# The last stage of a two-layer transformer kernel: norms, feed-forward and store, from four blocks into one block over four groups of tiles

## What was changed

The calls of `norm_phase` for ln3, `ffn_phase` and `norm_phase` for ln4 become one block, `tail_phase`. Each of the three norms has its own statistics and two buffers of normed tiles and is worked through in groups of four tiles: "branch" is the norm of the delta stage's output, "input" that of the residual ahead of the feed-forward, "output" the last one. The last group of "output" is split in two, of two tiles each. GpSimd takes the roots group by group, in the order `ORDER`.

SyncE issues the six loads at the start of the block, the down weights last, with a semaphore of their own for gate and up. VectorE's stream has the dequantisation of the gate weights between the aggregation and the normalising of the first group of "branch", that of the up weights at the same place of "input", and that of the down weights behind it. The norms of the other groups stand between the hidden tiles of the bands. TensorE transposes four tiles at the start (`turn(0)`) and four more after each of the first three bands. The output tiles of a band are computed after the second hidden tile of the next band. Nothing is looped any more: all streams are written out. SyncE stores each group of "output" when it is added, five stores in all.

The diff, cut:

```diff
--- before.py
+++ after.py
@@ -938,93 +938,282 @@
                 dve.scalar_tensor_tensor(c.Y[:, t, :], back[1][:, t, :], top[:, t, 1:2], c.Y[:, t, :], ALU.mult, ALU.add)
 
 
-def ffn_phase(c, wg_dram, wu_dram, wd_dram, gs_dram, us_dram, ds_dram):
+def tail_phase(c, a, out_dram):
 
 
     nc = c.nc
-    NB, B = 4, T // 4
+    NB, TILES = 4, NT // 4
+    B = TILES * P
     ZERO_POINT = 128.0
+    ROUNDS = ("branch", "input", "output")
+    EARLY = 2
...
+        def unit(r, i):
+
+            if r == "output" and i >= NB - 1:
+                return TILES * (NB - 1) + 2 * (i - NB + 1), 2
+            return TILES * i, TILES
+
+        OUT_UNITS = NB + 1
+        ORDER = [("branch", 0), ("input", 0), ("branch", 1), ("input", 1)]
+        for b in range(1, NB):
+            ORDER += [("branch", b + 1)] * (b + 1 < NB) + [("output", b - 1)] + [("input", b + 1)] * (b + 1 < NB)
+        ORDER += [("output", NB - 1), ("output", NB)]
+        number = {x: i for i, x in enumerate(ORDER)}
+        added_no = {x: i for i, x in enumerate(x for x in ORDER if x[0] != "input")}
 
         @block.sync
         def _(sp):
-            for i, src in enumerate((wg_dram, wu_dram, wd_dram)):
-                sp.dma_start(wq[:, i, :], src).then_inc(s["ffn_in"], 16)
-            sp.dma_start(scale[:, 0, :], gs_dram).then_inc(s["ffn_in"], 16)
-            sp.dma_start(scale[:, 1, :], us_dram).then_inc(s["ffn_in"], 16)
-            sp.dma_start(out_scale[:, :], ds_dram.broadcast_to([P, D])).then_inc(s["ffn_in"], 16)
+            sp.dma_start(wq[:, 0, :], a["ffn_g"]).then_inc(s["g_in"], 16)
+            sp.dma_start(wq[:, 1, :], a["ffn_u"]).then_inc(s["u_in"], 16)
+            sp.dma_start(scale[:, 0, :], a["ffn_gs"]).then_inc(s["d_in"], 16)
+            sp.dma_start(scale[:, 1, :], a["ffn_us"]).then_inc(s["d_in"], 16)
+            sp.dma_start(out_scale[:, :], a["ffn_ds"].broadcast_to([P, D])).then_inc(s["d_in"], 16)
+            sp.dma_start(wq[:, 2, :], a["ffn_d"]).then_inc(s["d_in"], 16)
+            out = out_dram.rearrange("(t p) d -> p t d", p=P)
+            for i in range(OUT_UNITS):
+                t, n = unit("output", i)
+                sp.wait_ge(added, was["added"] + added_no["output", i] + 1)
+                sp.dma_start(out[:, t:t + n, :], c.X[:, t:t + n, :]).then_inc(stored, 16)
+            sp.wait_ge(stored, was["stored"] + 16 * OUT_UNITS)
 
+        @block.gpsimd
+        def _(pool):
+            pool.memset(mhalf[:, :], -0.5).then_inc(rstd_done, 1)
+            pool.wait_ge(rstd_done, was["rstd_done"] + 1)
+
+            def root(r, i):
+                t, n = unit(r, i)
+                k = number[r, i]
+                pool.wait_ge(var_done, was["var_done"] + k + 1)
+                pool.tensor_scalar(rstd[r][:, t:t + n], mv[r][:, t:t + n, 1], LN_EPS, None, ALU.add
+                                   ).then_inc(rstd_done, 1)
+                pool.wait_ge(rstd_done, was["rstd_done"] + 2 * k + 2)
+                pool.tensor_tensor(rstd[r][:, t:t + n], rstd[r][:, t:t + n], mhalf[:, 0:n], ALU.pow
+                                   ).then_inc(rstd_done, 1)
+
+            for r, i in ORDER:
+                root(r, i)
 
         @block.tensor
         def _(pe):
-            pe.sem_inc(s["hidden_done"], 2)
...
+            def turn(g):
+                pe.wait_ge(scaled, was["scaled"] + number["input", g] + 1)
+                for i in range(2 * g, 2 * g + 2):
+                    if i >= 2:
+                        pe.wait_ge(copied, was["copied"] + i - 1)
+                    for j in range(2):
+                        for k in range(KD):
+                            last = pe.transpose(tp[i % 2][:, j, k, :],
+                                                normed["input"][g % 2][:, 2 * (i % 2) + j, k * P:(k + 1) * P],
+                                                c.ident[:, :])
+                    last.then_inc(turned, 1)
 
+            def widen(b, m):
+                n = FT * b + m
+                if n == 0:
+                    pe.wait_ge(s["dequantised"], 2)
+                if m == 0:
+                    pe.wait_ge(copied, was["copied"] + 2 * b + 2)
+                if n >= 2:
+                    pe.wait_ge(s["hidden_done"], n - 1)
+                for weights, ps, done in ((wg, g_ps, "g_done"), (wu, u_ps, "u_done")):
+                    for k in range(KD):
+                        last = pe.matmul(ps[m % 2][:, :], weights[:, k, m * P:(m + 1) * P],
+                                         c.XT[:, k, b * B:(b + 1) * B], start=(k == 0), stop=(k == KD - 1))
+                    last.then_inc(s[done], 1)
+
+            def narrow(b, q):
+                n = TILES * b + q
+                if n == 0:
+                    pe.wait_ge(s["dequantised"], 3)
+                if n >= 2:
+                    pe.wait_ge(s["y_scaled"], n - 1)
+                for m in range(FT):
+                    if q == 0 and m >= FT - 2:
                         pe.wait_ge(s["hidden_done"], FT * b + m + 1)
+                    last = pe.matmul(y_ps[q % 2][:, 0:D], ht[b % 2][:, m, q * P:(q + 1) * P], wd[:, m, :],
+                                     start=(m == 0), stop=(m == FT - 1))
+                last.then_inc(s["y_done"], 1)
+
+            turn(0)
+            for b in range(NB):
+                for m in range(FT):
+                    widen(b, m)
+                    if b and m == EARLY - 1:
+                        for q in range(TILES):
+                            narrow(b - 1, q)
+                if b + 1 < NB:
+                    turn(b + 1)
+            for q in range(TILES):
+                narrow(NB - 1, q)
...
+            def copy(g):
+                for i in range(2 * g, 2 * g + 2):
+                    act.wait_ge(turned, was["turned"] + i + 1)
+                    act.activation(c.XT[:, :, 2 * i * P:(2 * i + 2) * P].rearrange("p k (j c) -> p j k c", j=2),
+                                   tp[i % 2][:, :, :, :], ACT.Copy).then_inc(copied, 1)
+
+            copy(0)
+            act.wait_ge(s["d_in"], 64)
+            for b in range(NB):
+                for m in range(FT):
+                    n = FT * b + m
+                    act.wait_ge(s["g_done"], n + 1)
+                    if n >= 2:
+                        act.wait_ge(s["hidden_done"], n - 1)
+                    act.activation(sg[m % 2][:, :], g_ps[m % 2][:, :], ACT.Silu, scale=scale[:, 0, m:m + 1]
+                                   ).then_inc(s["silu_done"], 1)
+                if b + 1 < NB:
+                    copy(b + 1)
...
+            source = {"branch": c.Y, "input": c.X, "output": c.Y}
+
+            def spread(r, i):
+                t0, n = unit(r, i)
+                if r == "input":
+                    dve.wait_ge(added, was["added"] + added_no["branch", i] + 1)
+                if r == "output":
+                    dve.wait_ge(s["y_scaled"], t0 + n)
+                for t in range(t0, t0 + n):
+                    last = dve.bn_stats(stats[r][:, t, :], source[r][:, t, :])
...
+            def normalise(r, i):
+                t0, n = unit(r, i)
+                dve.wait_ge(rstd_done, was["rstd_done"] + 2 * number[r, i] + 3)
+                if r == "input" and i >= 2:
+                    dve.wait_ge(turned, was["turned"] + 2 * i - 2)
+                for t in range(t0, t0 + n):
+                    last = dve.tensor_scalar(normed[r][i % 2][:, t - t0, :], source[r][:, t, :], mv[r][:, t, 0:1],
+                                             rstd[r][:, t:t + 1], ALU.subtract, ALU.mult)
+                last.then_inc(scaled, 1)
+
+            def add(r, i):
+                t0, n = unit(r, i)
+                dve.wait_ge(scaled, was["scaled"] + number[r, i] + 1)
+                dve.tensor_tensor(flat(c.X[:, t0:t0 + n, :]), flat(c.X[:, t0:t0 + n, :]),
+                                  flat(normed[r][i % 2][:, 0:n, :]), ALU.add).then_inc(added, 1)
+
+            def dequantise(i, landed, loads=1):
+                dve.wait_ge(s[landed], 16 * loads)
...
+            def hide(b, m):
+                n = FT * b + m
+                dve.wait_ge(s["silu_done"], n + 1)
+                dve.wait_ge(s["u_done"], n + 1)
+                if m == 0 and b >= 2:
+                    dve.wait_ge(s["y_done"], TILES * (b - 1))
+                dve.scalar_tensor_tensor(ht[b % 2][:, m, :], u_ps[m % 2][:, :], scale[:, 1, m:m + 1],
+                                         sg[m % 2][:, :], ALU.mult, ALU.mult).then_inc(s["hidden_done"], 1)
+
+            def scale_y(b, q):
+                t = TILES * b + q
+                dve.wait_ge(s["y_done"], t + 1)
+                dve.tensor_tensor(c.Y[:, t, :], y_ps[q % 2][:, 0:D], out_scale[:, :], ALU.mult
+                                  ).then_inc(s["y_scaled"], 1)
+
+            spread("branch", 0)
+            settle("branch", 0)
+            dequantise(0, "g_in")
+            normalise("branch", 0)
+            add("branch", 0)
+            spread("input", 0)
+            settle("input", 0)
```

(98 more changed lines are left out.)

55 lines of the change are left out of this document (21 added, 34 removed).

## The computation

```python
x = x + _layernorm(attn(_layernorm(x)))          # 16 heads of 16, rotary
x = x + _layernorm(moe(_layernorm(x)))           # 16 experts, 2 of them per row, and a shared one
x = x + _layernorm(delta(_layernorm(x)))         # gated delta rule, 32 value heads of 128
x = x + _layernorm(ffn(_layernorm(x)))           # the last layer
```

```python
g = h @ Wg.T    # 256 -> 1024
u = h @ Wu.T    # 256 -> 1024
y = (silu(g) * u) @ Wd.T    # 1024 -> 256
```

## The kernel as it stood

| what | value |
|---|---|
| median of three runs | 4212.71 us (4212.41 to 4215.71) |
| the profiled execution | 4216.65 us |
| its span | 4214.9 us |
| TensorE busy | 3658.9 us, 87% |
| VectorE busy | 2922.3 us, 69% |
| ScalarE busy | 2496.1 us, 59% |
| GpSimd busy | 1866.8 us, 44% |

### Profiler output for the unedited kernel

One profiled execution on the slowest core, in us unless ns is written; L12 is line 12 of the kernel. 1 busy time (PEld: TensorE's weight loads), 2 busy tenths in 40 slices (PEclk: granted clock), 3 DMA queues, 4 the chain that ended last, 5 costly groups with the idle time before them and its releaser, 6 DMA issues. The chain is left out here.

```text
span 4214.9 us, 72253 instructions
## 1 busy us (share of the span) xinstructions
PE 3658.9 (87%) x23438; PEld 2282.9 (54%) x23438; DVE 2922.3 (69%) x6899; ACT 2496.1 (59%) x6628; POOL 1866.8 (44%) x4565
## 2 busy tenths in 40 slices
PE   3569999999859725999999999999999999998396
PEld 2332333332335413777777777777777777777253
DVE  5249888887042255888888888888888888886522
ACT  2444666667312205777777777777777777776210
POOL 0000000000030124877777777777777877776100
PEclk7778999999769858999999999999999999999698
DMA  0000000000051301111111111111111111110000
GB/s 30 0 0 1 1 1 1 1 1 1 3 198 57 89 21 37 26 38 38 27 38 38 38 28 38 38 37 28 38 38 38 28 38 38 30 35 21 32 0 20
DMA packets 193777, 127.24 MB, mean 30 GB/s; under 512 B 147858, under 2 KB 178451, under 8 KB 190484
## 3 DMA queue, kind: packets, MB, share of 16 engines
q1 hardware_dynamic: 190356, 114.48, 10.1%
q0 software_dynamic: 3072, 8.39, 0.6%
HBM read 87.22 MB, written 35.39 MB: 29 GB/s over the span
## 5 line engine op out<-in xcount | busy, mean ns | idle before, releaser
L1702 POOL TENSOR_TENSOR dl_blocks_tmp<-dl_blocks_l,dl_blocks_x 128x60 f32<-128x60 f32 (+24 forms) x1984 | 711.1, 358 | 308.2 <-DMA dl_blocks_l<-lm_dram 172.2
L1707 POOL TENSOR_TENSOR dl_blocks_x<-dl_blocks_x,dl_blocks_tmp 128x60 f32<-128x60 f32 (+24 forms) x1984 | 704.7, 355 | 155.4
L550 DVE TENSOR_REDUCE part_max<-mx 128x1 f32<-128x512 f32 x1024 | 637.1, 684 | 80.6 <-PE mx L412 80.4
L486 ACT ACTIVATE normed_t<-sc 128x1024 f32<-128x1024 f32 x512 | 496.4, 1021 | 221.7 <-PE sc L423 221.4
L1859 DVE SCALAR_TENSOR_TENSOR dl_conv<-dl_raw,dl_weights,dl_conv 128x512 f32<-128x512 f32 x768 | 581.7, 785 | 27.4 <-ACT dl_conv L1630 22.9
L1401 PE MATMUL prep<-normed_t,dl_weights 128*128 128x512 f32 x1024 | 483.1, 595 | 19.4 <-DMA dl_weights<-in_w_delta 17.4
L412 PE MATMUL mx<-k_t,q_t 96*128 96x512 bf16 x1024 | 373.8, 400 | 11.3 <-DVE part_max L550 9.6
L395 POOL COPY v_staged<-v 128x256 f32<-128x256 f32 x16 | 6.3, 400 | 703.9 <-PE o_ps L435 703.9
L423 PE MATMUL sc<-q_t,k_t 99*128 99x512 bf16 x1024 | 305.1, 380 | 0.6
L1560 ACT ACTIVATE dl_q_state<-rec_a,t_neg_decay 128x128 f32<-128x128 f32 x512 | 159.8, 365 | 241.4 <-DVE dl_r L1764 241.4
L1506 PE MATMUL gate_y_ps<-dl_weights,dl_gated_t 128*128 128x256 f32 x1024 | 273.2, 390 | 0.9 <-ACT dl_gated_t L1575 0.9
(11 more groups left out here) (279 smaller groups left out, 8073.4 us busy)
## 6 DMA issues: line engine op xcount, KB each, us to landing
dl_blocks_l<-lm_dram SPq DMA_DIRECT2D x256, 128.0 KB, 2.7
dl_weights<-in_w_delta SPq DMA_DIRECT2D x16, 1032.0 KB, 5.0
lm_dram<-dl_lm SPq DMA_DIRECT2D x256, 32.0 KB, 1.7
xs_dram<-dl_blocks_x SPq DMA_DIRECT2D x64, 128.0 KB, 2.5
dl_inverse_t<-xs_dram SPq DMA_DIRECT2D x256, 32.0 KB
rows_dram<-moe_y_rows SPq DMA_DIRECT2D x1, 6016.0 KB, 22.3
moe_x_rows<-rows_dram SPq DMA_DIRECT2D x47, 128.0 KB, 2.2
back_dram<-moe_y_rows SPq DMA_DIRECT2D x47, 128.0 KB, 1.7
```

The lines of the kernel that those rows point to most:

```text
L486: act.activation(probs[:, e % 2, u * 2 * BQ:(u + 1) * 2 * BQ], flat(sc[u][:, :, :]), ACT.Exp, scale=float(DH) ** -0.5).then_inc(s["exp_don ...
L550: dve.reduce_max(part_max[:, t % NT, x[2]:x[2] + 1], bank_of(x)[:, :], AX.X).then_inc(s["ring_read"], 1)
L1702: pool.tensor_tensor(out, L[:, 0:i, i].unsqueeze(1).broadcast_to([P, NM - c0, i]), Xs[:, c0:NM, i:i + 1].broadcast_to([P, NM - c0, i]), AL ...
L1707: pool.tensor_tensor(Xs[:, c0:NM, 0:i], Xs[:, c0:NM, 0:i], out, ALU.add).then_inc(s["solve_step"], 1)
```

## A guess before measuring

TensorE bounds the matmul stretch at full clock, with 90 us of VectorE's norms ahead of and behind it. 45.7 - 1.7 + 22.3 + 4.7 = 71.0 us less than 4212.71 gives 4141.7 us; own range 4138 to 4146, outer 4134 to 4153.

## Measured

The edit saved 1.8% of the run time.

The changed kernel takes 4137.98 us (median of four runs, 4136.74 to 4138.45), the kernel before 4212.56 beside it. The ratio is 0.9821 with a 95% interval from 0.9804 to 0.9838: 1.8% less, 74.6 us. Forecast were 4141.7 us and 71.0 us. The profiled execution takes 4138.45 us, its span 4136.7.

A forecast was written before the change was run, and what follows sets the result against it.

The forecast's parts named there:

- Opening: From the delta stage's end to the first matmul: 3961.7 instead of 4007.40, 45.7 us less.
- The exclusion of VectorE and GpSimd: Opening, step 5: GpSimd's second root waits for VectorE's dequantisation of u, back at 3957.5 instead of 3956.4.
- Matmul stretch: First to last matmul: four gaps go (4.6 us less), three turns come in (6.3 more); net 1.7 us more.
- the slow start: First matmuls of the stretch: a slower pace costing some 2.3 us, taken as the same in both kernels.
- End: Last norm, behind the last matmul: 4.7 us against 27.0, 22.3 us less.
- Store: Last store, 256 KB: lands in 2.8 us, bounds 2.5 and 3.5; 4.7 us less.
- a delta stage that moves: Ahead of the changed block: the prediction is wrong if the delta stage itself moves.
- no contention: Rival, opening: VectorE and GpSimd do not hold each other up; 1.1 us less, 4140.6 us; chance 18%.
- weights late: Rival, opening: g is usable only 10.4 us after issue; 5.7 us more, 4147 us; chance 6%.
- VectorE does not hold TensorE: Opposite of a rival: unrolled VectorE instructions at loop pace hold TensorE between tiles; 12.7 us with opening, 4154; chance 10%.
- the loss of clock at the turns: Rival, matmul stretch: TensorE's clock falls at each turn, three more slow starts, 6.9 us, 4149 us; chance 3%.
- the rival of the slower kernel: Rival, matmul stretch: TensorE's written-out instruction stream is not fed fast enough; above 4213 us; chance 3%.

The follow-up runs named there:

- stats_x3: Changed kernel with the statistics of groups 1 and 2 of each norm taken three times; matmul stretch 172.40 us, sum behind the delta stage 196.83 us.
- the second comparison: The changed kernel run again, unchanged, against the kernel before; ratio 0.9823 (0.981 to 0.9836).
- control_before: The kernel before, unchanged, against itself; ratio 1.0003 (0.9994 to 1.0012), 271.27 us behind the delta stage, which ends at 3940.03.
- u_later: Changed kernel with the up weights dequantised behind the normalising of the first input group instead of ahead of it; opening 16.93 us, sum 196.40 us.
- stats_x7: Changed kernel with the statistics of groups 1 and 2 of each norm taken seven times; matmul stretch 209.98 us, sum 234.46 us.
- late_weights: Changed kernel with six loads held until the first input group is normalised, gate and up weights dequantised behind it; opening 19.75 us, sum 199.42 us.
- warm: Changed kernel with 28 extra identity transposes on TensorE while it waits for the first group; opening 16.81 us, matmul stretch 170.99, sum 194.53.

## Review

### Why the prediction was right

The median of 4137.98 us lies 3.7 below the 4141.7 forecast: inside the outer range (4134 to 4153), and 0.02 below the forecast's own (4138 to 4146). Behind the delta stage the traces differ by 72.9 us against 71.0, and each of the four pieces is within 0.8 us of its forecast, so the mechanism is the one described. Some of the closeness is luck, as the pieces show.

*Opening*, 45.7 forecast, 45.97 measured; here misses cancel. g landed 5.3 us after its issue instead of 4.8, which put VectorE's dequantisation 0.54 us later (5.61 instead of 5.07 us after the end of the delta stage); VectorE waited 3.48 us instead of 2.6, also because it had begun 0.32 us after that end instead of 0.60. Against that, 4.41 us instead of 4.65 lie between the start of the first normalising and that of the second dequantisation, and the second root was back 1.25 us behind the end of that dequantisation instead of 1.75. The exclusion of VectorE and GpSimd was the step that I took on a thin row (0.28 us); here GpSimd's step ends at 3950.79, 0.09 us behind VectorE's dequantisation, and is 0.88 us longer, and moving one line gave 0.87 of the opening back, where I had priced it at 1.1. The rule of the Trainium skill ("SBUF — State Buffer", Who interferes with whom) holds here for the whole instruction.

*Matmul stretch*, 1.7 more forecast, 1.29 measured. The turns take 1.77 us instead of 2.1, so 5.3 in all, and the four matmuls behind each are 0.1 longer, which I had left out (0.3); the four gaps of 1.16 are gone (4.6); an output band takes 13.82 us instead of 13.91 (0.4); and the slow start, which I took as equal, cost 0.7 more (eight matmuls in 6.37 instead of 5.70). Sum 1.3. Whether any of the 0.7 belongs to the change is not shown: that start scattered from 4.90 to 6.48 us over like kernels. That VectorE's insertions cost nothing was right, as stats_x3 shows with some 4.4 us in a slot and an unchanged 167.50 behind the eighth matmul.

*End*, 22.3 forecast, 22.83 measured: 4.13 instead of 4.7. Of the 0.6 us, 0.4 are the root's way: 1.14 us from the last aggregation to the normalising, where I had added up 1.52 (0.44 and 0.37 of it handovers of the looped kernel). *Store*, 4.7 forecast, 5.4 measured: 256 KB land in 2.1 us, less than the 2.5 of the nearest row, and below my bound. I took the nearer size for a floor, which it isn't.

The medians differ by 74.6 us, and by 74.0 in the second comparison. The 1.1 to 1.7 us above the 72.9 are in no piece; the scatter ahead of the block is larger. I had named a delta stage that moves as a sign of being wrong. It ended 5.3 us earlier in the trace after, and control_before, 3.6 us earlier with unchanged code, shows that this is scatter.

Of the rivals: no contention is refuted by u_later; weights late is not what happened, but g's landing is the largest wait left on VectorE in the opening; VectorE does not hold TensorE, which waits only at the three turns; the loss of clock at the turns is not there (gap 0.74, clock 1.00), though stats_x7 shows it behind waits of 3.1 to 4.25 us; the rival of the slower kernel, an instruction stream not fed, has no trace: the written-out matmuls follow each other every 0.429 us as the looped ones did.

What the prediction did not see is how the gain is divided. It reckoned the early load as part of the 45.7; with the loads held back, late_weights is still 71.9 us faster than the kernel before (271.27 to 199.42), so the net share of the early load is 1.1. The 71.9 are the norms taken in groups and set between the tiles, together with what came along: the store in parts (5.4), a start that needs only gate and up weights, and streams written out instead of looped. Of these only the place of the last norm (21.0) and of the first two (23.5) were tried by themselves; the loops were not.

### What to carry to other kernels

Work of an engine that has room goes between the tiles of the engine that is the bound: here VectorE does 66.1 us of work in the matmul stretch instead of 30.4 without one wait of TensorE on it, with a largest insertion of 1.8 us where 4.4 fit; find that reserve before you go over it, because a wait of the bound engine beyond it is paid twice, in the wait (24.9 us in stats_x7) and in the clock behind it (12.6). Two parts of a change that cover the same stretch don't add up: the early load was worth 10.2 us alone and 1.1 net beside the other part, where its consumer stood in the way of the norm. In what is left, look for an instruction that waits in an in-order queue ahead of others that could run (the dequantisation for g), and for pairs of VectorE and GpSimd that begin together.

### What the runs showed of the hardware

- TensorE's granted clock was 0.50 behind a wait of 4.25 us between full stretches (stats_x7), and 1.00 behind gaps of 0.74 us and over those of 1.16. Each of the waits of 3.09 to 4.25 us was followed by 1.7 to 3.1 us of lost pace.
- Transposes alone brought the clock up: behind 28 of them in 5.40 us (warm) the first matmuls were at full pace. Without them, like kernels took 4.90 to 6.48 us for the same first eight matmuls.
- A GpSimd instruction on 128x4 elements took 1.11 us instead of 0.23 beside a VectorE dequantisation of 1.19; that one lost nothing (1.22 and 1.23 for the two others).
- Written out, four statistics of 256 columns take 1.41 us; the loop of the earlier trace rows took 0.49 for each.
- ScalarE turned 2048 integer columns into float32, with 128 subtracted, in 1.91 us, VectorE in 1.23.
